# q's second copy on ScalarE, k's copy behind the subtraction on GpSimd, and x's parts requested in step 8

**Trace summary.** How to read it: one execution, slowest core, us unless ns; L and a number is a source line. 1 busy time by engine, 2 the same in 40 slices (tenths; PEclk the granted TensorE clock), 3 DMA queues, 4 the chain that set the end, 5 groups by cost and what they waited for, 6 DMA issues and landing times.

```text
span 3893.5 us, 45153 instructions
## 1 busy us (share of the span) xinstructions
PE 3619.6 (93%) x15968; PEld 2877.3 (74%) x15968; DVE 2830.6 (73%) x2719; ACT 2233.0 (57%) x2434; POOL 2488.0 (64%) x1361
## 2 busy tenths in 40 slices
PE   6888889999999999999999999999999999999998
PEld 5666667777777777777777777777777777777776
DVE  6777777777777787777777777776777777767773
ACT  4555565556655566555655556555565556655552
POOL 2565666666666666667666666666666666666663
PEclk9999999999999999999999999999999999999999
DMA  2222232233323333332423333223333233322343
GB/s 98 86 76 86 90 125 95 95 133 114 114 98 114 117 119 111 103 127 90 139 96 105 122 109 125 95 101 118 120 110 106 92 120 116 122 93 82 117 140 128
DMA packets 184575, 423.25 MB, mean 109 GB/s; under 512 B 21920, under 2 KB 32800, under 8 KB 184352
## 3 DMA queue, kind: packets, MB, share of 16 engines
q1 hardware_dynamic: 184352, 420.37, 31.7%
HBM read 326.18 MB, written 93.72 MB: 108 GB/s over the span
## 4 chain that ended last, share of the span: by engine, by line
PE 68%; DVE 11%; POOL 9%; issue 4%; ACT 4%; DMA 3%; SPq 1%; POOLq 0%; ACTq 0%; DVEq 0%
PE ps_c L899 21%; PE ps_m L929 10%; PE ps_s L1008 7%; PE ps_s L1010 7%; PE ps_o L962 7%; PE ps_o L959 7%; DVE sums L826 6%; PE ps_c L917 5%; POOL pl L559 5%; POOL qa L524 3%; ACT work L659 2%; DVE nmx L750 2%; PE ps_m L1039 2%; DMA xs<-x_dram 2%; PE ps_c L948 1%
## 5 line engine op out<-in xcount | busy, mean ns | idle before, releaser
L559 POOL TENSOR_TENSOR pl<-work,ph 128x1024 fp32r<-128x1024 f32 x768 | 1880.3, 2448 | 1265.5 <-DVE sums L826 807.9
L659 ACT ACTIVATE work<-ps_s 128x1024 f32<-128x1024 f32 x768 | 785.4, 1023 | 1179.7 <-PE ps_s L1010 1175.6
L750 DVE TENSOR_REDUCE nmx<-ps_m 128x1 f32<-128x1024 f32 x764 | 933.5, 1222 | 468.4 <-PE ps_m L929 468.3
L826 DVE TENSOR_TENSOR sums<-sums,work 128x1024 f32<-128x1024 f32 x576 | 877.2, 1523 | 122.8 <-ACT work L659 122.0
L671 ACT ACTIVATE ph<-work 128x1024 fp32r<-128x1024 f32 x768 | 814.2, 1060 | 22.5
L929 PE MATMUL ps_m<-ka,qa 128*128 128x512 f32 x1528 | 503.1, 410 | 187.0 <-POOL qa L524 112.4
L1008 PE MATMUL ps_s<-qa,ka 128*128 128x512 f32 x1536 | 517.7, 419 | 19.5 <-DMA qb<-max_row 18.9
L929 PEld LDWEIGHTS ps_m<-ka,qa 128*128 128x128 f32 x1528 | 267.5, 191 | 320.8 <-issue 143.6
L1010 PE MATMUL ps_s<-qb,kb 65*128 65x512 f32 x1536 | 492.1, 402 | 0.0
L962 PE MATMUL ps_o<-pl,v 128*128 128x512 f32 x1536 | 482.6, 396 | 5.1 <-POOL pl L559 5.1
L959 PE MATMUL ps_o<-ph,v 128*128 128x512 f32 x1536 | 484.7, 397 | 1.3 <-DVE work L837 1.3
(11 more groups left out here) (149 smaller groups left out, 4682.1 us busy)
## 6 DMA issues: line engine op xcount, KB each, us to landing
w_h<-wo_hi_scratch SPq DMA_DIRECT2D x86, 384.0 KB, 4.2
w_l<-wo_lo_scratch SPq DMA_DIRECT2D x86, 384.0 KB, 5.4
wqk_h<-w_hi_scratch SPq DMA_DIRECT2D x84, 384.0 KB, 4.1
wqk_l<-w_lo_scratch SPq DMA_DIRECT2D x84, 384.0 KB, 4.5
work<-inv_scratch SPq DMA_DIRECT2D x96, 256.0 KB, 3.7
o_scratch<-oh SPq DMA_DIRECT2D x94, 256.0 KB, 2.0
o_scratch<-ol SPq DMA_DIRECT2D x94, 256.0 KB, 2.3
work<-x_dram SPq DMA_DIRECT2D x90, 256.0 KB, 4.7
```

The source lines that it names most:

```text
L559: nc.gpsimd.tensor_tensor(pl[:, s % 2, :], p_f[:, s % 2, :], ph[:, s % PH, :].bitcast(F32), ALU.subtract).then_inc(p_lo, 1)
L659: nc.scalar.activation(p_f[:, s % 2, :], ps_s[:], ACT.Exp).then_inc(p_exp, 1)
L750: nc.vector.tensor_reduce(nmx[:, hd % 2, m:m + 1], bank[:], AX_X, ALU.max, negate=True).then_inc(max_done, 1)
L826: nc.vector.tensor_tensor(sums[:], p_f[:, (s - 1) % 2, :] if t == 1 else sums[:], p_f[:, s % 2, :], ALU.add).then_inc(p_sum, 1)
```

**Timings so far.**

- median of 3 runs: 3896.9 us (3892.39 to 3899.74)
- profiled execution: 3895.34 us, its span 3893.5 us
- TensorE busy: 3619.6 us (93% of the span)
- VectorE busy: 2830.6 us (73%)
- GpSimd busy: 2488.0 us (64%)
- ScalarE busy: 2233.0 us (57%)
- mean DMA rate: 109 GB/s
- granted TensorE clock: 0.986 of full speed

**Computes.**

```python
# x: (8, 768, 32, 32); 12 heads of 64; s = 1024 tokens
xn = group_norm(x, groups=32)                     # (g - mean) / sqrt(var + 1e-5)
xs = xn.reshape(b, c, s).transpose(0, 2, 1)
q, k, v = split(xs @ in_proj_w.T + in_proj_b, 3)  # each (b, 12, s, 64)
scores = einsum('bhqd,bhkd->bhqk', q, k) / sqrt(64)
attn = softmax(scores, axis=-1)
o = einsum('bhqk,bhkd->bhqd', attn, v)
out = x + (o @ out_proj_w.T + out_proj_b)         # back in x's layout
```

**Patch.** ScalarE makes the second copy of q's high part, right behind the two activations that read the projection. GpSimd makes only the second copy of k, and does so behind its subtraction of the step instead of ahead of it. The request for the next image's x parts (786 KB each, three slices of 512 columns, which VectorE takes its statistics from in steps 0, 1 and 5 of the next pair) moves from the end of SyncE's list for a pair to ahead of the spread of the first head's reciprocals.

```diff
--- before.py
+++ after.py
@@ -448,6 +448,11 @@
                     sp.wait_ge(stats_done, CT + (b + 1) * PARTS)
                     for j in range(3):
                         load_slot(b + 1, j)
+                if b + 1 < B and pair < PARTS:
+                    sp.wait_ge(x_lo, (b + 1) * CT)
+                    sp.wait_ge(stats_done, CT + b * PARTS + pair)
+                    src = x_dram[b + 1].rearrange("p j s -> p (j s)")[:, pair * PART * HALF:(pair + 1) * PART * HALF]
+                    sp.dma_start(xs[:].rearrange("p r s -> p (r s)")[:, 0:PART * HALF], src).then_inc(part_in, 16)
 
                 spread_rcp(2 * n)
                 if PAIRS <= n + 1 < N:
@@ -474,11 +479,6 @@
                 if b and pair == PAIRS // 2 - 1:
                     sp.wait_ge(chain_done, number[outs[1]] + 1)
                     load_o(b - 1, 1, slice(0, PAIRS), (ohs, ols), o_in)
-                if b + 1 < B and pair < PARTS:
-                    sp.wait_ge(x_lo, (b + 1) * CT)
-                    sp.wait_ge(stats_done, CT + b * PARTS + pair)
-                    src = x_dram[b + 1].rearrange("p j s -> p (j s)")[:, pair * PART * HALF:(pair + 1) * PART * HALF]
-                    sp.dma_start(xs[:].rearrange("p r s -> p (r s)")[:, 0:PART * HALF], src).then_inc(part_in, 16)
 
             spread_rcp(HEADS - 1)
             for e in range(2):
@@ -521,8 +521,6 @@
 
                 name, n, h, i = c
                 pool.wait_ge(qk_hi, 2 * nth[c])
-                nc.gpsimd.tensor_copy(qa[D:P, h, half_of(i)], qa[0:D, h, half_of(i)]).then_inc(q_dup, 1)
-                pool.wait_ge(q_dup, nth[c])
                 nc.gpsimd.tensor_copy(kb[0:D, h, half_of(i)], ka[D:P, h, half_of(i)]).then_inc(k_dup, 1)
                 pool.wait_ge(k_dup, nth[c])
 
@@ -542,13 +540,6 @@
             for s in range(TILES):
                 n, g = divmod(s, STEPS)
                 b, pair = divmod(n, PAIRS)
-                if g % 2 == 0:
-                    c = slots[n][g // 2 - 1] if g else slots[n - 1][7] if n else chains[4]
-                    if c and c[0] == "qk":
-                        wait(pool, p_lo, s)
-                        wait(pool, o_norm, NH * (n if g >= 8 else n - 1))
-                        wait(pool, o_lo, NH * (n - 1) + (2 if g > 8 else 1 if g > 6 else 0))
-                        duplicate(c)
                 if n and g in (6, 8):
                     o_low(n - 1, g // 8, oh[:], ol[:])
                 if n and g in (4, 5):
@@ -557,6 +548,13 @@
                 pool.wait_ge(p_sum, added(s))
                 wait(pool, pv, s - 1)
                 nc.gpsimd.tensor_tensor(pl[:, s % 2, :], p_f[:, s % 2, :], ph[:, s % PH, :].bitcast(F32), ALU.subtract).then_inc(p_lo, 1)
+                if g % 2 == 0:
+                    c = slots[n][g // 2 - 1] if g else slots[n - 1][7] if n else chains[4]
+                    if c and c[0] == "qk":
+                        pool.wait_ge(p_lo, s + 1)
+                        wait(pool, o_norm, NH * (n if g >= 8 else n - 1))
+                        wait(pool, o_lo, NH * (n - 1) + (2 if g >= 8 else 0))
+                        duplicate(c)
                 if b + 1 < B and pair == PARTS and g == 10:
                     rstd(b + 1)
                     pool.wait_ge(gn_rstd, b + 2)
@@ -603,6 +601,8 @@
                     for rows, dst in ((slice(D, P), ka), (slice(0, D), qa)):
                         nc.scalar.activation(dst[rows, h, half_of(i)], bank[rows, :], ACT.Identity,
                                              bias=ball[rows, col:col + 1]).then_inc(qk_hi, 1)
+                    act.wait_ge(qk_hi, 2 * nth[c])
+                    nc.scalar.activation(qa[D:P, h, half_of(i)], qa[0:D, h, half_of(i)], ACT.Copy).then_inc(q_dup, 1)
                 elif name == "v":
                     act.wait_ge(chain_done, number[c] + 1)
                     if i == 0:
```

**Effect.** Change in run time: -2.8%.

The changed kernel takes 3790.2 us (3787.7 to 3790.7, 4 runs) against 3898.3 us for the kernel before (4 runs): a ratio of 0.9724, with an interval of 0.9707 to 0.9741, or 108.1 us less. The prediction was 3787 us.

A forecast was written before the change was run, and what follows sets the result against it. The prediction took TensorE to bound the kernel, with about 274 us idle. It summed about 105 + 20, less some 15 us returning as waits for VectorE's maxima: 3896.9 - 110 = 3787 us, range 3762 to 3825 us.

The forecast's parts named there:

- That TensorE bounds the kernel, and that its wait for q's copy is the thing to win: TensorE busy 3619.6 of 3893.5 us; its largest wait is for GpSimd's copy of q, 82 times, 112.4 us.
- Why q's copy came late: Third step of a head: GpSimd copies q only from 2017.85 to 2019.36, its subtraction being ahead; TensorE idles 1.15 us.
- That nearly all of the 112.4 us would go, less some 15 us returned: ScalarE's copy ends 0.9 us before TensorE asks; some 15 us return as waits for VectorE's maxima.
- That the delay of the exponential would not bind: The exponential moves back 0.7 us, to near 2018.4; TensorE's next scores want it only six matmuls after 2018.36.
- That the earlier request of x's parts is worth 15 to 25 us: Ends VectorE's 45.5 us wait; TensorE's waits for reciprocal (18.9 us) and part of its row's (14.7 us) follow.
- That k's copies could wait for the subtraction: GpSimd's copies of k are wanted a good five steps later, so they can follow its subtraction.
- The strongest way to a slower kernel: ScalarE's 192 copies, 132 us, delay exponentials, sums, subtractions, maxima; TensorE waits 132 us, saving 112: about 3917 us; slower 0.04.

**Why the prediction was right, and where a step of it missed.**

**That TensorE bounds the kernel, and that its wait for q's copy is the thing to win: right.** Only about 274 us of the span were TensorE's idle time, 112.4 us of it in 82 waits for GpSimd's copy of q, ahead of the first row maximum of a head. In the changed kernel that wait is 6.1 us. With q's copy alone moved to ScalarE the kernel took 3814.7 us against 3897.3 us, 82.7 us of the 108.1 us.

**Why q's copy came late: this step missed the larger part.** The prediction held GpSimd's subtraction, which stands ahead of the copy, responsible. It looked at when the copy started and not at why it took 1.51 us. The main cause of the measured gain is a collision: VectorE's running sum, which reads two tiles in SBUF (the core's on-chip memory), started 0.18 us ahead of GpSimd's copy and held it up by 0.9 us, just where TensorE waits. In the step of the kernel before that was followed, the sum ran from 2017.67 to 2018.89 us and the copy from 2017.85 to 2019.36. Such copies take 0.61 us otherwise. Of the 192 copies in the kernel before, 83 took more than 1 us, 80 of them started beside a running sum, and 111.6 of TensorE's 112.4 us of waiting came behind such copies. Three runs show it. With a useless copy added on ScalarE and GpSimd's work untouched, exponential and sum came 0.7 us later, GpSimd's copy of q was through before the sum (mean 640 ns), and the kernel took 3820.2 us against 3897.2 us: 77.0 us gained by adding work. With k's copy on ScalarE instead of q's it took 3811.4 us. With k's copy left out, so that GpSimd had less to do but the sum came as early as before, it took 3893.4 us, and the wait stayed at 112.9 us.

The subtraction had a part as well. With k's copy on ScalarE hardly any copy of q was held up, and TensorE still waited 37.4 us for it, as GpSimd only starts it when the subtraction is over. It is also what brings the copy behind the sum: without it ahead, the copy could have run from 2016.75, when q's part was written, to 2017.36, ahead of the sum. That is an estimate from this one step; no run moved GpSimd's copy of q ahead of the subtraction.

The Trainium skill, "SBUF — State Buffer", section "SBUF: two separate sides", states that VectorE with two SBUF inputs and a GpSimd operation that reads SBUF exclude each other on a shared port pair: whoever starts first holds it for its whole instruction, and the other blocks. The traces agree nearly: 1.51 us behind a sum of 1.22 us, 0.61 us when the copy starts first. A copy that began anew at the sum's end (2018.89) would end at 2019.50; it ended at 2019.36, so 0.14 us of it were not lost. The same 0.47 us from the sum's end to the copy's end stand in all 80 cases.

**That nearly all of the 112.4 us would go, less some 15 us returned: right in direction, the return was larger.** The wait for VectorE's maxima rose from 59.7 to 85.7 us, by 26 us. ScalarE's copy, 0.63 us, pushes the exponential, the sum and so the maximum back; TensorE is there sooner and waits, 0.24 us in a step of the changed kernel that was followed, in 138 places instead of 51. Moving q's copy away altogether brought hardly more (82.7 us) than the useless copy (77.0 us) and no more than moving k's (86.0 us), and the waits say why: with q's copy moved, TensorE's maximum matmuls waited 6.1 us for the copy, 86.7 for VectorE's maxima and 15.7 for its row of reciprocals, 108.5 us; with k's copy moved it was 37.4, 57.9 and 14.7 us, 110.0 us. So a copy of q that is ready sooner than it is without the collision turned one wait into the other here, and little more. Whether a copy put behind the exponential on ScalarE would keep those 26 us was not tried.

**That the delay of the exponential would not bind: right for the scores, wrong for the maxima.** TensorE's scores waited 0.6 us for an exponential before and 0.9 us in the changed kernel. The prediction looked only at who wants the exponential on TensorE. VectorE wants it too, ahead of the maximum.

**That the earlier request of x's parts is worth 15 to 25 us: right in size, one of its two rows was wrong.** Moved alone it gave 23.8 us, and put back in the changed kernel it cost 24.8 us. TensorE's wait for the reciprocal went from 18.9 us to none, but the wait for the reciprocals' row, which was counted in, stayed (14.7 us before, 14.8 us with the request moved alone). Besides the reciprocal, the rows of these two profiled executions, 18.8 us apart, show 3.0 us less waiting for the maxima, 6.6 us more for q's copy and 4.3 us less busy time of TensorE, at nearly the same clock (0.987 against 0.986); why these moved stays open. The other 5.0 us of the 23.8 lie between the profiled executions and the medians.

**That k's copies could wait for the subtraction: right.** With and without it the kernel took 3815.0 and 3814.7 us.

**The strongest way to a slower kernel,** ScalarE's 132 us delaying every exponential on the path, did not happen. ScalarE's copies took 121 us in all (631 ns each), and the same delay taken by itself made the kernel faster.

Taken together the forecast of 105 + 20 - 15 us stands against 106.3 us of waits for q's copy that went, 26.0 us that returned at the maxima and some 24 us for x's parts: 104 us of the 108.1 us measured. The sum held, as moving the copy away from GpSimd removes its wait whatever made it late; that the number fits says nothing for the cause named, which was the smaller one. In part it is also luck: 11 us more than forecast returned at the maxima, and x's parts gave 4 us more.

**What to carry to other kernels.**

When the profile names an operation as the one waited for, compare its duration in that place with its median elsewhere before asking how to move it: 1.51 us against a median of 0.61 us was the larger part of the story here, and the trace of the kernel before had both. Look for a GpSimd copy on the path that starts just behind a VectorE operation reading two tiles from SBUF. In this kernel the order of the two was changed by a delay elsewhere, and that alone was worth 2%. To tell relief from a shift in time, give the work to the other engine without taking it away, and take it away without giving it.

**What the runs showed of the hardware that was not expected.**

A useless 0.63 us copy on ScalarE, 192 times, made the kernel 77.0 us (2%) faster. GpSimd's copy of 64x512 float32 takes 0.61 us alone and 1.51 us when VectorE's sum of 128x1024 began 0.18 us ahead of it, in three kernels alike; the sum itself kept its 1.22 to 1.23 us then. The other way round the sum suffers: its median is 1.23 us, its mean 1.52 us, and up to 3.4 us were seen, while VectorE's maxima, which read PSUM (the memory that the matmuls write), took 1.22 us in the mean in all kernels. In the kernel before, 265 of the 672 sums took more than 1.3 us, and each of them started while GpSimd was at work, mostly on its subtraction. Such a sum ended about 1.08 us after GpSimd's instruction; where that instruction had no more than about 0.14 us to go, the sum lost nothing.
